# Layer 0's two row chunks in TensorE's column halves, one bank of sums a pass, and the last tiles of layer 1 by halves of heads

## The diff under test

- Start: W0 and a0 are loaded on the queue of SyncE, behind x and ahead of adj, and not on ScalarE's. TensorE transposes h before W0; ScalarE copies these transposes first and squares the first half before it waits for the product of W0 and a0.
- Layer 0's products: the column halves of TensorE hold the two row chunks and no longer the two tiles of a jq, so both tiles add into one bank; the denominators take the next bank, which alternates by pass. The copies out of a pass fall from three to two, and its 8 products with `pairI` (which also added the two halves) become 4 plain transposes of 128 columns. `turn` numbers the handoffs of the last tiles in their new order.
- Small steps of later passes move to later tiles: the flag of classes, the scores of layer 1, the early maxima (`bmE`), one step of layer norm.
- End of layer 1: the last three tiles run through the first half of heads, then through the second. The denominators, factors, projections and adds of the first half stand between the tiles of the second. Both halves have a short chain of their own; GpSimd scales 6 heads in two goes (4, 2) instead of 5 in one, ScalarE 2 instead of 3.

```diff
...
-    OLD_P = 5
+    OLD_P = (4, 6)
...
+            for t in range(2):
+                sp.dma_start(w0b[t * F:(t + 1) * F, t, 0:F], W0).then_inc(ld_w0, 16)
+            sp.dma_start(a0s[:, :], a0).then_inc(ld_w0, 16)
...
-                pool.wait_ge(fab_made, 1)
-                nc.gpsimd.tensor_tensor(
-                    O[:, :, 0:OLD_P, :], O[:, :, 0:OLD_P, :],
-                    fab[:, 0, :].rearrange("p (b h) -> p b h", h=H)[:, :, 0:OLD_P].unsqueeze(3)
-                    .to_broadcast([P, IB, OLD_P, F]), ALU.mult).then_inc(old_p, 1)
+                for Q, (h0, h1) in enumerate(((0, OLD_P[0]), OLD_P)):
+                    pool.wait_ge(fab_made, Q + 1)
+                    nc.gpsimd.tensor_tensor(
+                        O[:, :, h0:h1, :], O[:, :, h0:h1, :],
+                        fab[:, 0, :].rearrange("p (b h) -> p b h", h=H)[:, :, h0:h1].unsqueeze(3)
+                        .to_broadcast([P, IB, h1 - h0, F]), ALU.mult).then_inc(old_p, 1)
...
-            act.wait_ge(zeroed, 1)
-            for t in range(2):
-                act.dma_start(w0b[t * F:(t + 1) * F, t, 0:F], W0).then_inc(ld_w0, 16)
-            act.dma_start(a0s[:, :], a0).then_inc(ld_w0, 16)
+            h0_transposed(0)
+            h0_transposed(1)
             act.wait_ge(w0T_ps, 1)
             nc.scalar.activation(w0T[:, :], ps[0:F, 4, 0:F], ACT.Copy).then_inc(w0T_sb, 1)
-            h0_transposed(0)
+            ln_square(0, 0, NT // 2)
             act.wait_ge(wa_ps, 1)
             for t in range(2):
                 half = slice(t * F, (t + 1) * F)
                 nc.scalar.activation(w0b[half, t, F:F + 2], ps[half, 4, F:F + 2], ACT.Copy).then_inc(wa_sb, 1)
-            h0_transposed(1)
-            ln_square(0, 0, NT // 2)
             ln_square(1, NT // 2, NT)
...
-                for m, bank in ((2, 2), (0, 3 * (q % 2)), (1, 3 * (q % 2) + 1)):
+                for m, bank in ((1, 3 * (q % 2) + 1), (0, 3 * (q % 2))):
...
+                for Q in range(NQ):
+                    for jt in range(NT - US, NT):
+                        if Q > 0 or jt > NT - US:
+                            stage(n - 1, jt, range(4 * Q, 4 * Q + 4))
+                for Q in range(NQ):
+                    for b in (2, 0, 1):
+                        evacuate(last_seg, 3 * Q + b)
+                    factors(last_seg + Q, Q)
+
+                act.wait_ge(fab_made, 2)
                 act.wait_ge(merged, 4 * (last_seg - 1))
-                for h in range(OLD_P, H):
+                for h in range(OLD_P[1], H):
...
-            LN_AT = {24: (0,), 25: (1,), 27: (2,), 28: (3, 4, 5), 29: (6, 7, 8), 30: (9, 10, 11, 12, 13, 14), 31: (15,)}
+            LN_AT = {24: (0,), 25: (1,), 28: (2,), 29: (3, 4, 5, 6, 7, 8), 30: (9, 10, 11, 12, 13, 14), 31: (15,)}
...
-                    if p == NP - 1 and jt == 22:
+                    if p == NP - 1 and jt == 23:
                         dve.wait_ge(bmE_tr, 1)
                         link.mark(nc.vector.tensor_reduce(bm8E[:, :], ps[0:H, 5, 0:P], AX.X, ALU.max))
-                    if p == NP - 1 and jt == 23:
+                    if p == NP - 1 and jt == 24:
                         link.after_all()
                         nc.vector.tensor_copy(bmrepE[:, :], bm8E[:, :].to_broadcast([H, P])).then_inc(bmE_rep, 1)
-                    if p == NP - 1 and jt == 28:
+                    if p == NP - 1 and jt == 29:
...
-                    if p == 2 and jt == 12:
+                    if p == 2 and jt == 22:
                         dve.wait_ge(sq_made, NG)
                         nc.vector.tensor_reduce(flagsq[:, NG:NG + 1], flagsq[:, 0:NG], AX.X, ALU.max)\
                             .then_inc(flag_in, 1)
-                    if p == 2 and jt == 28:
+                    if p == 3 and jt == 3:
                         dve.wait_ge(flag_tr, 1)
                         link.mark(nc.vector.tensor_reduce(flagcol[:, 0:1], ps[0:1, 5, 0:P], AX.X, ALU.max))
-                    if p == 2 and jt == 29:
+                    if p == 3 and jt == 4:
                         link.after_all()
                         nc.vector.tensor_scalar(flagcol[:, 1:2], flagcol[:, 0:1], 0.25 * G8 * CH, None, ALU.is_gt)\
                             .then_inc(flag_sum, 1)
-                    if p == 2 and jt == 30:
+                    if p == 3 and jt == 5:
...
+                for Q in range(NQ):
+                    for jt in range(NT - US, NT):
+                        probs(last_seg, jt, range(4 * Q, 4 * Q + 4))
...
+                for Q in range(NQ):
+                    heads = slice(4 * Q, 4 * Q + 4)
+
+                    def by_block(a):
+                        return a.rearrange("p (b h) -> p b h", h=H)[:, :, heads]
+                    pres, t1, t2, Lp = (by_block(tiny[:, m, :]) for m in range(4))
+                    arg0, arg1 = (by_block(abarg[:, m, :]) for m in range(2))
+                    ab0, ab1 = (by_block(ab[:, m, :]) for m in range(2))
+                    fab0, fab1 = (by_block(fab[:, m, :]) for m in range(2))
+                    denQ, denTQ, rdenQ, cstQ = (by_block(a[:, :]) for a in (den, denT, rden, cst))
+                    dve.wait_ge(den_tr, Q + 1)
+                    link(nc.vector.tensor_copy(denTQ, ps[:, (6, 1)[Q], :].rearrange("p (b h r) -> p b h r", b=IB, r=32)[:, :, :, 0]))
+                    dve.sem_inc(den_got, 1)
+                    link(nc.vector.tensor_scalar(pres, denTQ, 0.0, None, ALU.is_gt))
+                    link.mark(nc.vector.tensor_tensor(t1, LL[:, :, (n - 1) * H + 4 * Q:(n - 1) * H + 4 * Q + 4], pres, ALU.mult))
+                    link(nc.vector.tensor_scalar(t2, pres, ABSENT, -ABSENT, ALU.mult, ALU.add))
+                    link(nc.vector.tensor_tensor(Lp, t1, t2, ALU.add))
+                    link(nc.vector.tensor_tensor(t1, Lp, cstQ, ALU.max))
+                    link.mark(nc.vector.tensor_tensor(arg0, cstQ, t1, ALU.subtract))
+                    nc.vector.tensor_tensor(arg1, Lp, t1, ALU.subtract).then_inc(ab_arg, 1)
+                    dve.wait_ge(ab_done, last_seg + Q)
+                    link.mark(nc.vector.tensor_tensor(denQ, denQ, ab0, ALU.mult))
+                    link(nc.vector.tensor_tensor(t2, denTQ, ab1, ALU.mult))
+                    link(nc.vector.tensor_tensor(denQ, denQ, t2, ALU.add))
+                    link(nc.vector.reciprocal(rdenQ, denQ))
+                    nc.vector.tensor_tensor(fab0, ab0, rdenQ, ALU.mult).then_inc(fab_made, 1)
+                    link(nc.vector.tensor_tensor(fab1, ab1, rdenQ, ALU.mult))
+                    for m in (2 * Q, 2 * Q + 1):
+                        h = 2 * m
+                        dve.wait_ge(proj_ps, m + 1)
+                        link.mark(nc.vector.tensor_tensor(
+                            accT[:, :, h:h + 2, :],
+                            ps[:, (2, 7, 5, 6)[m], :].rearrange("p (b h f) -> p b h f", b=IB, f=F),
+                            wide(fab[:, 1, :])[:, :, h:h + 2, :], ALU.mult))
+                    link.after_all()
+                    link(nc.vector.tensor_tensor(accT[:, :, 4 * Q:4 * Q + 2, :], accT[:, :, 4 * Q:4 * Q + 2, :],
+                                                 accT[:, :, 4 * Q + 2:4 * Q + 4, :], ALU.add))
+                    link(nc.vector.tensor_tensor(accT[:, :, 4 * Q, :], accT[:, :, 4 * Q, :], accT[:, :, 4 * Q + 1, :], ALU.add))
+                    link(nc.vector.tensor_tensor(res[:, :, :], accT[:, :, 4 * Q, :], (x1, res)[Q][:, :, :], ALU.add))
...
+            h_transposed(0)
+            h_transposed(1)
             pe.wait_ge(ld_w0, 48)
             nc.tensor.transpose(ps[0:F, 4, 0:F], w0b[0:F, 0, 0:F], identF[0:F, 0:F]).then_inc(w0T_ps, 1)
-            h_transposed(0)
             pe.wait_ge(w0T_sb, 1)
             for p0 in (0, F):
                 last = nc.tensor.matmul(ps[p0:p0 + F, 4, F:F + 2], w0T[:, :], a0s[:, :], start=True, stop=True)
             last.then_inc(wa_ps, 1)
-            h_transposed(1)
...
-                    for half in range(2):
-                        for e in range(TG):
-                            last = nc.tensor.matmul(ps[F * e:F * e + F, bank + half, :], W0e[:, jq * TG + e, :], moving(e, half),
-                                                    start=first, stop=last_jq)
+                    for e in range(TG):
+                        for half in range(2):
+                            last = nc.tensor.matmul(ps[F * half:F * half + F, bank, :], W0e[:, jq * TG + e, :],
+                                                    moving(e, half), start=first and e == 0,
+                                                    stop=last_jq and e == TG - 1)
...
-                    if jq == 0 and p > 0:
-                        pe.wait_ge(a0_sb, 3 * (p - 1) + 1)
                     for half in range(2):
                         for e in range(TG):
                             r, jt = 32 * (2 * half + e), jq * TG + e
-                            last = nc.tensor.matmul(ps[r:r + 32, 2, :], d0e[:, jt:jt + 1].to_broadcast([P, 32]),
```

(155 more changed lines are left out.)

27 lines of the change are left out of this document (3 added, 24 removed).

## The computation

```python
# x: 4096 x 64, adj: 4096 x 4096 int32, 0 or 1
h = relu(layernorm(x))
# layer 0: attention of one head
Wh = h @ W
e = leaky_relu((Wh @ a_src)[:, None] + (Wh @ a_dst)[None, :], 0.2)
x = x + elu(softmax(where(adj > 0, e, -9e15), axis=1) @ Wh)
# layer 1: 8 heads, 8 edge classes (adj is the class)
h = relu(layernorm(x))
Q, K, V = h @ Qw + Qb, h @ Kw + Kb, h @ Vw + Vb
e = S1[i, adj[i, j]] + S2[j, adj[i, j]]        # S1, S2: scores of Q, K per class and head
e = where(adj >= 0, leaky_relu(e, 0.2), 0)
x = x + einsum('ijh,jhd->ihd', softmax(e, axis=1), V).reshape(4096, 512) @ Pw + Pb
```

## The kernel as it stood

| | before |
|---|---|
| three runs, median (lowest to highest) | 621.65 us (621.37 to 622.82) |
| the profiled execution's own time | 622.15 us |
| its span (slowest core; all cores) | 620.3 us (615.0 to 620.3) |
| busy TensorE, VectorE, ScalarE | 587.4, 566.9, 437.7 us (95, 91, 71%) |
| chain that ended last | TensorE 60%, DMA 24%, VectorE 8%, ScalarE 5% |
| read from HBM | 76.88 MB |

### Profiler output for the unedited kernel

How to read it: one execution, slowest core, us unless ns; L and a number is a source line. 1 busy time by engine, 2 the same in 40 slices (tenths; PEclk the granted TensorE clock), 3 DMA queues, 4 the chain that set the end, 5 groups by cost and what they waited for, 6 DMA issues and landing times.

```text
span 620.3 us, 9631 instructions; the slowest of 8 cores (615.0 to 620.3 us)
## 1 busy us (share of the span) xinstructions
PE 587.4 (95%) x3558; PEld 199.9 (32%) x3558; DVE 566.9 (91%) x867; ACT 437.7 (71%) x949; POOL 3.0 (0%) x7
## 2 busy tenths in 40 slices
PE   1699999999999889998999999999999999999997
PEld 1524423224223322422322233332232233332325
DVE  4699887987989799999999999999999999999955
ACT  1879879788867667854858867864966888776514
POOL 0000000000000000000000000000000000000001
PEclk9989999999999999999999999999999999999999
DMA  8999999999999953000003000000000000000000
GB/s 239 289 341 280 335 345 347 305 343 344 319 335 344 337 207 136 2 1 2 1 1 136 2 1 1 1 1 2 0 1 1 2 0 1 2 1 1 2 1 12
DMA packets 11765, 77.84 MB, mean 125 GB/s; under 512 B 2137, under 2 KB 2169, under 8 KB 3138
## 3 DMA queue, kind: packets, MB, share of 16 engines
q1 hardware_dynamic: 11474, 77.15, 37.3%
q10 hardware_dynamic: 240, 0.03, 0.0%
HBM read 76.88 MB, written 0.29 MB: 124 GB/s over the span
## 4 chain that ended last, share of the span: by engine, by line
PE 60%; DMA 24%; DVE 8%; ACT 5%; issue 3%; SPq 0%; ACTq 0%; DVEq 0%
PE ps L1512 34%; DMA raw<-in_adj 22%; PE ps L1519 17%; PE ps L1317 3%; ACT pos L381 3%; DVE T L1000 2%; PE ps L1557 2%; DMA a0s<-in_a 2%; DVE T L869 2%; PE ps L1327 1%; ACT bt L478 1%; DVE stat L784 1%; DVE T0s L1000 0%; ACT wh L428 0%; PE ps L1570 0%
## 5 line engine op out<-in xcount | busy, mean ns | idle before, releaser
L1000 DVE SCALAR_TENSOR_TENSOR T<-R,th,M 128x512 f32<-128x512 f32 x336 | 227.0, 745 | 0.3 <-ACT M L622 0.3
L869 DVE SCALAR_TENSOR_TENSOR T<-r,th,pos 128x1024 f32<-128x1024 f32 x128 | 158.0, 1278 | 12.2 <-PE ps L1327 5.8
L632 ACT ACTIVATE Ws<-h,bt 128x64 f32<-128x64 f32 x512 | 131.7, 337 | 52.1 <-PE ps L1519 28.8
L1512 PE MATMUL ps<-T,Ws 128*64 128x512 f32 x672 | 151.3, 596 | 0.1
L381 ACT ACTIVATE pos<-raw 128x2048 bf16<-128x2048 int32 x64 | 121.0, 1908 | 29.4 <-DMA raw<-in_adj 29.2
L1317 PE MATMUL ps<-T,wh 128*64 128x512 f32 x512 | 121.6, 608 | 5.7 <-DVE T L869 5.7
L1000 DVE SCALAR_TENSOR_TENSOR T0s<-R,th,M 128x512 f32<-128x512 f32 x176 | 120.2, 745 | 3.3 <-PE ps L1519 3.3
L1519 PE MATMUL ps<-T,bt 128*32 128x512 f32 x672 | 80.0, 596 | 2.2 <-DVE T L1000 2.2
L1512 PE MATMUL ps<-T0s,Ws 128*64 128x512 f32 x352 | 80.3, 597 | 0.0
L1512 PEld LDWEIGHTS ps<-T,Ws 128*64 128x64 f32 x672 | 46.0, 137 | 100.5 <-issue 93.8
L622 ACT ACTIVATE M<-Mt,onesF 128x512 bf16<-128x512 bf16 x64 | 46.3, 724 | 34.4 <-DVE T L1000 21.4
(11 more groups left out here) (219 smaller groups left out, 294.0 us busy)
## 6 DMA issues: line engine op xcount, KB each, us to landing
raw<-in_adj SPq DMA_DIRECT2D x64, 1024.0 KB, 19.1
R<-row_scores SPq DMA_DIRECT2D x3, 2048.0 KB, 7.3
r<-layer_row_scores SPq DMA_DIRECT2D x3, 512.0 KB, 22.4
xs<-in_x SPq DMA_DIRECT2D x2, 512.0 KB, 6.5
A0s<-in_qkv SPq DMA_DIRECT2D x1, 390.0 KB
bt<-in_a SPq DMA_DIRECT2D x1, 256.0 KB
row_scores<-sT SPq DMA_DIRECT2D x1, 144.0 KB
bt<-in_Pw SPq DMA_DIRECT2D x1, 128.0 KB
```

Of the source, the lines that this page charges most:

```text
L632: w = nc.scalar.activation(Ws[:, u, h, :], h0[:, jt, :], ACT.Copy, scale=dd[:, jt, S * H + h:S * H + h + 1])
L869: nc.vector.scalar_tensor_tensor(out=T0[:, num % TS, :], in0=r0[:, p % 2, :], scalar=th0[:, jt:jt + 1], in1=pos[:, (p * NG1 + jt // UJ) % ...
L1000: p = nc.vector.scalar_tensor_tensor(out=T[u][:, h, :], in0=R[g % 2][:, h, :], scalar=th[:, jt, S * H + h:S * H + h + 1], in1=M[:, u, :], ...
L1512: last = nc.tensor.matmul(ps[p0:p0 + F, 3 * Q + hh // 2, :], Ws[:, u, h, :], T[u][:, h, :], start=(jt == j0), stop=(jt == j1 - 1))
```

## A guess before measuring

Transfers were taken to set the pace in layer 0's middle, with TensorE almost without a gap from 225 us. Start -1.4, end of layer 0 -3 and tail +0.9 summed to -3.5 us: 618.1 us, range 614.0 to 621.3.

## Timing with the edit

The edit hardly moved the run time (-0.22%).

The changed kernel took 621.23 us (median; 620.28 to 622.45) against 622.85 for the kernel before: ratio 0.9978, 95% interval 0.9970 to 0.9985, so about 1.4 us faster, where 3.5 were forecast. Its profiled execution took 621.25 us.

The account below looks back on a forecast made before the run.

Parts of the forecast that it names:

- strongest rival: Whole kernel: transfers and VectorE hide all of layer 0's savings, the tail costs its 0.9 us, 622.5 us; no separate chance given.
- Start: Start of the kernel: squares' reductions begin about 5 us earlier, but only the queues' idle 1.4 us is counted as gain.
- End of layer 0: End of layer 0: shorter TensorE waits and cheaper transposes save it some 4 us, of which 3 us count as gain.
- Tail: End of layer 1, last values to last add: 8.7 us, added projections included, against 7.8 before, a loss of 0.9 us.

## Looking back

### Why the prediction missed: under the transfers TensorE's savings in layer 0 brought less than was summed, and the new tail cost nearly twice its term

The forecast was 3.5 us, the change brought 1.4. The time itself, 621.23 us, lies just inside the stated range (614.0 to 621.3), but that is chance as much as insight. The truth lies between the sum and its strongest rival, by which transfers and VectorE hide all of layer 0's savings.

**What the 1.4 us are made of.** The change gains 2.7 to 3.1 us before the early maxima of layer 1 (tile 18 of layer 0's last pass) and loses 1.6 to 1.8 us, 1.7 below, in the tail. With the tail of before put back alone the kernel took 0.9957 of the time before (0.9940 to 0.9974; 627.45 us before, on a second chip), 2.7 us less; the changed kernel took 0.9978 on the first chip (1.4 us less, plus the tail's 1.7 is 3.1). The stretch from the maxima to the last add is 400.1 to 400.8 us before and 401.9 on every core after. Part of the gain is a smaller spread between the cores: with the tail of before put back the mean of the 8 cores' spans fell by 1.95 us (623.48 to 621.53) and the slowest core's by 2.55 (625.52 to 622.97).

**The floor is the transfers; this is the main cause of the small gain.** The prediction said that transfers set layer 0's pace, and that held. With half of layer 0's value products left out, some 57 us of TensorE's work, the kernel took 0.9972 of the time before, against 0.9978 for the change itself. What TensorE saves, VectorE waits for elsewhere: from 45 to 215 us it waited 11.1 us for tiles that TensorE had to free and 0.3 for casts of landed units in the kernel before, 6.4 and 5.8 in the changed kernel, 0.4 and 14.8 with half the values on the second chip (means of the cores). So the kernel before did stand behind TensorE at times, and some of that could be gained; but behind it stood the transfers. The maxima wait for ScalarE's copy of scores, which stands behind the cast of a raw unit of adjacency: in the kernel after that unit lands at 212.10 us (192.43 + 19.67), the copy begins at 213.94 and the maxima at 214.37. From 90 us up to there the queues are 98 to 100% busy, at 330 GB/s up to 180 us and 345 up to 210. The second chip shows the same from the other side: at the same share of 0.99 to 1.00 it moved 320 to 327 GB/s in 90 to 180 us in the changed kernel's variants, their maxima came at 217 to 219 us (mean of the cores) instead of 213 to 214, and the kernel before took 627.45 us instead of 622.85. The Trainium skill (HBM Reference, Specifications) says that the two cores of a domain share its bandwidth, about 358 GB/s each; the 330 to 345 GB/s measured here with all 8 cores at work stay 4 to 8% below that share, so the trace agrees with it as an upper end.

**Start: right mechanism, and the size within its interval.** The forecast was that an earlier start, some 5 us on VectorE, would yield only the queues' idle 1.4 us. The reductions of the squares began 6.1 us sooner on the slowest core (11.46 against 17.54), VectorE's first tile 4.2 us sooner (3.1 as the mean); put alone into the kernel before, the start gave 1.2 us (ratio 0.9981, 0.9968 to 0.9994). The queues' idle time did not go wholly: their share stayed at 0.94 in 20 to 30 us and rose from 0.95 to 0.99 in 30 to 45, 0.6 us of the 1.4.

**End of layer 0: this step failed.** The prediction took TensorE's waits of 1.9, 1.2 and 0.8 us as removed, plus 0.6 us a pass for the transposes, and counted 3 us on top of the start's 1.4. The part ahead of the tail should have been 4.4 us; it was 2.7 to 3.1, and less the 1.2 of the start alone that leaves 1.5 to 1.9 where 3 were counted. Two things went otherwise. The largest wait stayed: TensorE still waited 1.8 us for the early maxima's product, and while the waits of 1.2 and 0.8 us went on the slowest core, a new one of 3.65 us for a copy of scores came up a pass earlier: TensorE was there 4.8 us sooner, the copy only 1.4. And what TensorE did save was off the path. It finished layer 0's values 2.5 us sooner (mean of the cores, 239.3 against 241.7 us), to little effect: behind the maxima VectorE is busy 20 of 20 us in 240 to 260, and the stretch from the maxima to the first projection is 163.1 us, where it was 162.8 on six cores and 163.5 on two.

**Do the savings overlap?** Undone one at a time, with the tail's cost taken off, the three parts left 2.7 us of gain (start undone), 2.3 (sums of layer 0 as before) and 2.2 (small steps at old tiles), and all together gave 2.7; any two of the three come near the whole. That looks like one floor under all three. But each of these figures has some 0.8 us to each side (1.1 the whole), and three shares of about 1 us that add up fit too. The mean of the 8 cores' spans, which scatters less, speaks for the overlap: it fell by 0.8 us with the start alone and by 1.95 us with everything but the new tail, and with the start undone by 0.55 us, 2.15 with the tail's 1.6 added, so nothing was lost with the start. The standard errors of these differences are 0.2 to 0.3 us; the overlap is likely and not shown.

**Tail: right sign, mis-sized.** The forecast was 8.7 against 7.8 us, a loss of 0.9; it was 1.7. Its part behind the last values had the right total (7.3 forecast, 7.16 measured; 7.85 before), in part by luck: the small chain took 2.9 us where 3.4 were counted, while the first copy came 0.7 us behind the values where 0.5 were counted, and the last add waited 0.23 us for TensorE's sum of the older heads behind GpSimd's scaling, which was not in the sum. The missed term is TensorE's work ahead of the last values. From the start of the third-last tile to the end of the last values it grew by 2.25 us, and the added projections less the saved transposes are only 2.0 + 0.5 - 1.0 = 1.5 of that. The other 0.7 us is the cutting itself: the same 96 product pieces now run mostly in blocks of 8, and a block of 8 pieces of sums of weights took 0.99 us where 16 in one block took 1.85, one of values 1.87 where 32 took 7.02. By these figures every new block costs 0.13 (weights) to 0.15 us (values) beside its pieces; nine begin in that stretch where four did, an estimate of 0.7 us. TensorE was without a gap there, so every such piece of work counted in full. (2.25 - 0.69 is 1.56 us, what the run with the old tail shows too; the last 0.2 of the 1.8 us by which this core's stretch grew lie in layer 1 ahead of the first projection.)

**What stays open.** Which of the three upstream parts is worth how much when alone: the intervals of these ratios are about 0.8 us to each side, and the parts differ by less. The small steps and the sums alone, each without the start, weren't tried, and neither were half the values in the kernel before.

### What to carry to other kernels

Before adding up savings on several engines of a stretch, find the one event that carries the stretch to the end (here a reduction that hangs on a landed tile; it fell 5.5 us apart on the 8 cores of one execution, and what followed it up to layer 1's first projection was the same to 0.7 us on all cores of both kernels) and ask of each saving whether it moves that event; savings that all feed the same queue can share one floor and then don't add up. Work that is moved ahead of a critical engine's last products in order to shorten the chain behind them pays only if it is less than what the chain loses: here 2.25 us were paid for 0.69. A small step moved behind its input is no gain if the engine that waits gets earlier as well; the wait stays, or comes up at another step.

### What the runs showed of the hardware

Less work made TensorE's clock lower. In the kernel after, the granted clock fell right behind a gap that the kernel before did not have on this core (stretches as above; TensorE is busy 5.00 of 5.00 us in 122 to 127 there):

```profile
117.00:122.00 5.00, 4.74 (x28) 1.02 (x28) 5.00 (x6) 0.88 (x1) 0.00 (x0) 1.00 0.96 327
122.00:127.00 5.00, 3.02 (x18) 0.73 (x20) 3.13 (x5) 4.00 (x4) 0.00 (x0) 1.00 0.99 344
127.00:130.40 3.40, 3.40 (x12) 0.57 (x14) 3.09 (x13) 3.37 (x4) 0.00 (x0) 0.50 1.01 330
130.40:135.00 4.60, 4.60 (x32) 1.33 (x32) 4.60 (x5) 3.06 (x2) 0.00 (x0) 1.00 1.00 342
```

TensorE was idle 1.98 us of 122 to 127 and ran the next 3.4 us at half its speed (1.2 GHz): 8 pieces of values took 3.59 us instead of 1.94. In the kernel with half the values the granted clock was 0.95 as the mean of all cores and runs, against 0.99 for the kernel before on the same chip. So its busy time fell by only 38 us (589.2 us in the changed kernel, 551.0 here): its pieces ran longer, 672 ns each instead of 625 for the values and 693 instead of 604 for the sums of weights. That it cost nothing at the end is argued, not shown: TensorE had slack there, as it waited 3.65 us more at 157 us. Where it has none, a wait of 2 us would have a second price of about 1.7 us behind it (an estimate, 3.59 - 1.94). The Trainium skill (TensorE: Matmul & The Clock Gate, Part 1) says that a block which watches how busy TensorE is halves its clock after it was idle; the rows agree in that the lower level followed idle time.

The other surprise is the chip itself: the kernel before took 0.7% longer on the second chip (627.45 against 622.85 us). It was not profiled there, but with the new start alone in it the stretch from the maxima on was as long as on the first chip (400.1 to 400.8 us), and with the new tail and half the values it was the changed kernel's 401.9: the difference arose ahead of the maxima, where transfers set the pace.
